# A two-block attention kernel: the opening written in a new order, weights stored without a gap, and more identity products between TensorE's first tasks

## The chip, the cores and the metric

The kernel runs on the eight cores of one Trainium2 chip, which are two dies of four cores. Each core works alone on four of the 32 images; nothing passes between cores. The time is the device time in microseconds of one launch, and that is the time of the slowest core. Names of engines: TensorE (PE, with its weight loads as PEld), VectorE (DVE), ScalarE (ACT), GpSimd (POOL) and SyncE (SP, whose queue issues all the transfers here). TensorE's clock has two levels, 1.2 and 2.4 GHz; the profile gives the granted clock as a share of the upper one, 0.50 or 1.00.

## What is computed

Two blocks of the same kind, one behind the other, on images of 128 channels and 32 x 32 pixels. They differ in the number of groups of the normalisation (32, then 8) and in their weights. Cut from the reference:

```python
def group_norm(x, w, b):
    xg = x.reshape(B, GROUPS, C // GROUPS, H, W)
    mu = xg.mean(axis=(2, 3, 4), keepdims=True)
    var = xg.var(axis=(2, 3, 4), keepdims=True)
    xn = ((xg - mu) * jax.lax.rsqrt(var + EPS)).reshape(B, C, H, W)
    return xn * w[None, :, None, None] + b[None, :, None, None]

hn = group_norm(x, gn_w, gn_b)
q = conv1x1(hn, wq, bq).reshape(B, C, H * W)
k = conv1x1(hn, wk, bk).reshape(B, C, H * W)
v = conv1x1(hn, wv, bv).reshape(B, C, H * W)
attn = jax.nn.softmax(jnp.einsum('bci,bcj->bij', q, k) * C ** -0.5, axis=-1)
o = jnp.einsum('bcj,bij->bci', v, attn).reshape(B, C, H, W)
return x + conv1x1(o, wo, bo)
```

## The kernel before

Work is float32 throughout; operands of the large products are split into a high and a low part (`split`), and a product is three matmuls on them (`split_product`). The weights are folded first: the query and key matrices into one (`g_t`), the value and output matrices into one (`ext_t`, with two more columns for bk), so that an image needs one projection for its queries and one for its values. For block 0 the fold (`setup`) happens in the opening, for block 1 behind slot 4 of step 1 (`SECOND_SETUP`).

The 1024 tokens of an image are eight tiles of 128. For each tile there are scores (six matmuls of 512 columns), a row maximum on VectorE that also adds a row term (`maxima`, L985), an exponential with its sum on ScalarE (`exponentials`, L559), a reciprocal, and a division on GpSimd or ScalarE (`divide`). Then probabilities are transposed (`transposes`, L766: eight transposes for a slot, in two halves), their high part is copied by ScalarE (`high_probs`, L550), their low part made by VectorE (`low_probs`, L1002), and `products` (six matmuls) add them to the output in `ps_out`. Tile n is the tile n mod 8 of step n // 8, so that tiles 0 to 7 belong to image 0 and tile 11 is the fourth of image 1.

There are eight steps (four images in each of two blocks), and a step has eight slots. In slot s of step a stand the scores of tile 8a + s, the transposes of a slot and the products for the transposes of the slot before. Image a's transposes begin in slot 6 of step a. Meanwhile the front of the next image is made: two averages over groups (`average`, a mean product and a variance product of one column each), statistics and normalisation, and five projections q0, q1 (two halves of the queries) and v0, v1, v2 (pieces of three, three and two value tiles). Where each of them stands is set by three tables: `BEHIND_SCORES`, `BEHIND_TRANSPOSES` and `AT_END`, by step and slot. `ORDER` is the list of these uses in TensorE's order; every wait on a bank counts in it (`use`, `emptied_before`).

The front of image 0 and step 0 form the opening, in which each engine's order is written out by hand: the functions `front` and `opening` of each engine. Image 0's first 128 queries (`qa`) are projected ahead of the other 384 (`q0`). In the opening, `ps_out` and `ps_trans` serve as further banks (`OPENING_BANK`, `scores_banks`). Each engine works in its own order and waits on semaphores; TensorE stands where its next matmul waits.

`warm` (L623) issues identity products on TensorE whose result nobody reads: a product with the 128 x 128 identity, two instructions each. `WARM` gives their numbers at five places among the first tasks. The fold of block 0 waits for the weights (`weights_loaded`, one transfer of 256 KB in pieces of 512 B, as a gap of `PAD` = 2 columns stands ahead of each matrix) and for `bk_placed`, two copies by GpSimd into that gap.

## Time and profile before

| | |
|---|---|
| median of 3 runs | 288.34 us (287.81 to 289.21) |
| the profiled execution | 288.75 us |
| its span, slowest core (core 2) | 287.0 us |
| spans of the eight cores | 284.5 to 287.0 us |
| busy on core 2: TensorE, VectorE, ScalarE, GpSimd | 278.0, 222.5, 209.7, 72.3 us |

The span reaches from the first to the last instruction of a core; what lies between it and the time of the execution is the launch. All the times in the rows are microseconds from the start of that core's span. TensorE's matmuls are pipelined and their ends are modelled, so the start of a row is surer than its end, and a busy share of 97% doesn't say that it works at full speed: at the lower clock the same work is busy for longer. What it waits for stands in brackets at a row's end, with the time that it stood idle and what ended that.

### The profile page before, as it was taken

The numbers are of one execution on the slowest core, as the hardware profiler recorded it, in microseconds if no ns is written. First come the engines' busy times: TensorE is split into PE (matmuls) and PEld (weight loads), VectorE is DVE, ScalarE is ACT, GpSimd is POOL, SyncE is SP. The second block draws the span as 40 slices with busy tenths as digits, with TensorE's granted clock in tenths as the row PEclk, the third lists the DMA queues.
The fourth block names the chain that finished last, engine by engine and source line by source line (L and its number), as shares of the span: only waits on it lengthen the run. The fifth ranks groups of instructions, "written<-read, shape, count | busy, mean of one in ns | idle before, by whom it ended". The sixth has DMA issues, their size and how long they took to land.

```text
span 287.0 us, 4357 instructions; the slowest of 8 cores (284.5 to 287.0 us)
## 1 busy us (share of the span) xinstructions
PE 278.0 (97%) x1537; PEld 234.5 (82%) x1537; DVE 222.5 (78%) x489; ACT 209.7 (73%) x350; POOL 72.3 (25%) x84
## 2 busy tenths in 40 slices
PE   6899899999999999999999999999999999999995
PEld 6787678888888888888888888888888888888883
DVE  2579869969797878977798788978888796877663
ACT  1336687788678887698867887699867887777841
POOL 4508910450026200451006400351004500111000
PEclk9579999999999999999999999999999999999999
DMA  4800000000000000000000000000100010000100
GB/s 122 244 0 3 0 0 2 1 0 2 0 2 2 0 0 0 2 0 3 1 0 2 0 0 0 2 0 2 74 1 2 0 73 0 2 0 0 76 37 37
DMA packets 2661, 5.00 MB, mean 17 GB/s; under 512 B 336, under 2 KB 1360, under 8 KB 2640
## 3 DMA queue, kind: packets, MB, share of 16 engines
q1 hardware_dynamic: 2640, 4.73, 5.0%
q8 instruction: 12, 0.20, 0.3%
q14 instruction: 9, 0.07, 0.1%
HBM read 2.63 MB, written 2.10 MB: 16 GB/s over the span
## 4 chain that ended last, share of the span: by engine, by line
PE 88%; DVE 4%; ACT 4%; DMA 2%; issue 1%; SPq 0%; DVEq 0%
PE ps_trans L766 17%; PE ps_out L645 11%; PE ps_out L647 10%; PE ps_out L646 10%; PE ps_scores L736 9%; PE ps_scores L737 9%; PE ps_scores L739 9%; PE ps_front L680 4%; DMA w_raw<-in_weights 2%; ACT probs L559 2%; DVE ps_scores L985 1%; PE ps_front L645 1%; PE ps_scores L766 1%; PE ps_front L647 1%; PE ps_front L646 1%
## 5 line engine op out<-in xcount | busy, mean ns | idle before, releaser
L550 ACT ACTIVATE probs_t_high<-ps_trans 128x512 fp32r<-128x512 f32 x120 | 65.1, 596 | 28.5 <-PE ps_trans L766 26.4
L985 DVE CUSTOM_DVE_ANT_0 ps_scores<-ps_scores,row_term 128x1024 f32<-128x1024 f32 x62 | 76.1, 1228 | 9.0 <-PE ps_scores L739 7.4
L1002 DVE TENSOR_TENSOR probs_t_low<-ps_trans,probs_t_high 128x512 fp32r<-128x512 f32 x120 | 77.1, 684 | 7.0 <-ACT probs_t_high L550 6.0
L559 ACT ACTIVATE probs<-ps_scores,neg_max 128x1024 f32<-128x1024 f32 x62 | 69.5, 1121 | 6.9 <-DVE neg_max L985 6.9
L766 PE MATMUL ps_trans<-identity,probs 128*128 128x128 f32 x480 | 62.3, 273 | 0.9 <-ACT probs L559 0.9
L766 PEld LDWEIGHTS ps_trans<-identity,probs 128*128 128x128 f32 x480 | 55.6, 140 | 8.2 <-POOL probs L428 1.3
L645 PE MATMUL ps_out<-probs_t_high,v_high 128*128 128x512 f32 x128 | 55.9, 437 | 0.0
L736 PE MATMUL ps_scores<-hn_s_high,g_high 128*128 128x512 f32 x122 | 50.1, 411 | 0.6 <-ACT probs L559 0.6
L647 PE MATMUL ps_out<-probs_t_high,v_low 128*128 128x512 f32 x128 | 50.4, 394 | 0.0
L646 PE MATMUL ps_out<-probs_t_low,v_high 128*128 128x512 f32 x128 | 50.2, 392 | 0.0
L737 PE MATMUL ps_scores<-hn_s_low,g_high 128*128 128x512 f32 x122 | 48.1, 395 | 0.0
L428 POOL TENSOR_SCALAR probs<-probs,inv_sum 128x1024 f32<-128x1024 f32 x28 | 31.5, 1127 | 54.7 <-DVE inv_sum L993 54.5
L566 ACT ACTIVATE probs<-probs,inv_sum 128x1024 f32<-128x1024 f32 x36 | 41.3, 1146 | 0.5 <-DVE inv_sum L993 0.5
L739 PE MATMUL ps_scores<-hn_s_high,g_low 128*128 128x512 f32 x122 | 37.8, 391 | 0.0
L422 POOL TENSOR_TENSOR rstd<-var_eps,minus_half 128x1 f32<-128x1 f32 x8 | 4.4, 555 | 113.5 <-DVE var_eps L898 113.5
L647 PEld LDWEIGHTS ps_out<-probs_t_high,v_low 128*128 128x128 f32 x128 | 24.0, 188 | 5.7
L736 PEld LDWEIGHTS ps_scores<-hn_s_high,g_high 128*128 128x128 f32 x122 | 23.3, 191 | 5.2 <-ACT probs L559 1.0
L645 PEld LDWEIGHTS ps_out<-probs_t_high,v_high 128*128 128x128 f32 x128 | 24.2, 189 | 3.7 <-DVE probs_t_low L1002 0.5
L739 PEld LDWEIGHTS ps_scores<-hn_s_high,g_low 128*128 128x128 f32 x122 | 22.9, 188 | 5.2
L737 PEld LDWEIGHTS ps_scores<-hn_s_low,g_high 128*128 128x128 f32 x122 | 23.1, 190 | 4.4
L646 PEld LDWEIGHTS ps_out<-probs_t_low,v_high 128*128 128x128 f32 x128 | 24.3, 190 | 2.9
L454 POOL TENSOR_TENSOR hn_s_low<-hn,hn_s_high 128x512 fp32r<-128x512 f32 x15 | 19.5, 1297 | 14.8 <-ACT hn_s_high L514 14.7
(126 smaller groups left out, 285.9 us busy)
## 6 DMA issues: line engine op xcount, KB each, us to landing
image<-in_x SPq DMA_DIRECT2D x3, 512.0 KB, 9.3
out<-result SPq DMA_DIRECT2D x3, 512.0 KB, 3.1
image<-in_x SPq DMA_DIRECT2D x2, 256.0 KB, 3.3
w_raw<-in_weights SPq DMA_DIRECT2D x2, 256.0 KB, 7.2
out<-result SPq DMA_DIRECT2D x2, 256.0 KB, 2.0
column<-in_vectors SPq DMA_DIRECT2D x1, 6.0 KB, 3.5
```

Of the source, the lines that this page charges most:

```text
L550: act.activation(probs_t[slot % 2][HIGH][:, part], trans_banks(slot, now)[:, part], ACT.Copy) \
L559: act.activation(probs[parity][:, tile, :], scores_banks(a, tile)[:, :], ACT.Exp, scale=-1.0, bias=neg_max[parity][:, tile:tile + 1], accu ...
L566: act.activation(probs[parity][:, tile, :], probs[parity][:, tile, :], ACT.Copy, scale=inv_sum[parity][:, tile:tile + 1]).then_inc(act_div ...
L645: pe.matmul(ps, stationary[HIGH], moving[HIGH], start=start, stop=False)
L646: pe.matmul(ps, stationary[HIGH], moving[LOW], start=False, stop=False)
L647: return pe.matmul(ps, stationary[LOW], moving[HIGH], start=False, stop=stop)
L736: pe.matmul(ps, queries[HIGH], hn_split[parity][HIGH][:, keys], start=True, stop=False)
L737: pe.matmul(ps, queries[HIGH], hn_split[parity][LOW][:, keys], start=False, stop=False)
L739: mm = pe.matmul(ps, queries[LOW], hn_split[parity][HIGH][:, keys], start=False, stop=True)
L766: mm = pe.transpose(trans_banks(slot, now)[:, at:at + P], probs[parity][:, 4 * half + j, key:key + P], identity[:, :])
L985: dve.tensor_tensor_reduce(out=banks[:, :], in0=banks[:, :], in1=row_term[parity][:, tile:tile + 1].broadcast_to([P, N]), scale=-1.0, scal ...
L1002: dve.tensor_tensor(low_part[:, part], trans_banks(slot, now)[:, part], high_part[:, part].bitcast(F32), ALU.subtract).then_inc(trans_empt ...
```

## The change

The tables `FIRST_FRONT` and the opening's entries of `BEHIND_SCORES` and `AT_END` go; the opening now reaches up to the third slot of step 1 (slots 0 to 2), and the loop over slots of step 1 starts at slot 3 (`FIRST_SLOT`). Each engine's `front` and `opening` become one hand-written `opening(zero, one, two)`; transposes, their copies and their low parts can be placed by halves. The weights lie without a gap and come in two transfers for each block, the score weights ahead of the vectors; bk's two columns are a matmul of their own instead of GpSimd's copies. ScalarE instead of VectorE evicts the folded value matrix (`setup_ext`). The value pieces of images 0 and 1 wait for the normalised image alone, not for its low part (`HN_READY`). The projections use other banks in the opening.

```diff
-WARM = (9, 2, 0, 2, 0)
+WARM = (10, 5, 2, 9)
+FIRST_SLOT = 3
...
-            sp.dma_start(column[:, :], vectors).then_inc(vectors_loaded, 16)
-            sp.dma_start(w_raw[0][:, :, PAD:PAD + C], weights[0]).then_inc(weights_loaded[0], 16)
+            sp.dma_start(w_raw[0][:, 0:2, :], weights[0][:, 0:2, :]).then_inc(score_weights_loaded[0], 16)
+            sp.dma_start(column[:, :], vectors).then_inc(vectors_loaded, 16)
+            sp.dma_start(w_raw[0][:, 2:4, :], weights[0][:, 2:4, :]).then_inc(value_weights_loaded[0], 16)
             sp.dma_start(image[1][:, :], images[1]).then_inc(image_loaded[1], 16)
...
+            def fold_scores(l):
+                pe.wait_ge(score_weights_loaded[l], 16)
+                scores_, _ = setup_banks(l)
+                pe.matmul(scores_[:, 0:C], matrix(l, "q"), matrix(l, "k"), start=True, stop=True)
+                pe.wait_ge(vectors_loaded, 16)
+                pe.matmul(scores_[:, EXT:EXT + 1], matrix(l, "k"), vector(l, "bq"), start=True, stop=True)
+                pe.matmul(scores_[:, C:EXT], matrix(l, "q"), vector(l, "bk").broadcast_to([P, EXT - C]),
+                          start=True, stop=True).then_inc(setup_pe, 1)
+            def fold_values(l):
+                pe.wait_ge(value_weights_loaded[l], 16)
...
+            def opening(zero, one, two):
+                pe.wait_ge(consts_made, IDENTITY_MADE)
+                warm(WARM[0])
+                pe.wait_ge(consts_made, CONSTS)
+                average("mean", 0)
+                warm(WARM[1])
+                average("var", 0)
+                warm(WARM[2])
+                fold_scores(0)
+                fold_values(0)
+                warm(WARM[3])
+                project("qa", 0)
+                project("v0", 0)
+                project("q0", 0)
+                scores_of_half(0, 0, 0, 0)
+                project("q1", 0)
+                scores_of_half(0, 0, 0, 1).then_inc(scores_ready, 1)
+                average("mean", 1)
+                scores(1, 0, 0, 1)
+                average("var", 1)
+                scores(2, 0, 0, 2)
...
+                project("v0", 1)
+                scores(6, 0, 0, 6)
+                project("q0", 1)
+                scores(7, 0, 0, 7)
+                transposes_half(0, 0, 6, one, 0)
+                transposes_half(0, 0, 6, one, 1)
+                project("v1", 1)
+                scores(8, 1, 1, 0)
+                transposes_half(0, 0, 7, one, 0)
+                transposes_half(0, 0, 7, one, 1)
+                project("v2", 1)
+                scores(9, 1, 1, 1)
+                products(0, 0, 7)
+                average("mean", 2)
+                scores(10, 1, 1, 2)
+                transposes_half(1, 1, 0, two, 0)
+                transposes_half(1, 1, 0, two, 1)
+                products(1, 1, 0)
+                project("q1", 1)
...
+            def opening(zero, one, two):
+                statistics(0, zero)
+                spreads(0)
+                variance(0)
+                gain_and_shift(0, 0)
+                setup_biases(0)
+                first_normalised(zero.source, FIRST_PARTS[0])
+                setup_low(0)
+                first_low_hn(0, FIRST_PARTS[0])
...
```

The first place is the head of TensorE's program, from the first identity products to the first projection. `ps_scores<-identity` are identity products, `mean_var` and `spread` the mean and the variance product, `w_raw` and `column` the fold, and the rows that write `ps_front` from `hn_s` the projection qa. Before:

```order
L623 MATMUL ps_scores<-identity 128x128 x9
L659 MATMUL ps_front<-mean_var,averager 128x1
L623 MATMUL ps_scores<-identity 128x128 x2
L659 MATMUL ps_out<-spread,averager 128x1
L634 MATMUL ps_scores<-w_raw 128x130
L635 MATMUL ps_scores<-column,w_raw 128x1
L637 MATMUL ps_scores<-w_raw 128x128
L638 MATMUL ps_scores<-column 128x1
L640 MATMUL ps_scores<-column,w_raw 128x1
L623 MATMUL ps_scores<-identity 128x128 x2
L645 MATMUL ps_front<-hn_s_high,g_t_high 128x128
```

The same place now, from the group behind the mean product on:

```order
L644 MATMUL ps_scores<-identity 128x128 x5
L685 MATMUL ps_out<-spread,averager 128x1
L644 MATMUL ps_scores<-identity 128x128 x2
L653 MATMUL ps_scores<-w_raw 128x128
L655 MATMUL ps_scores<-column,w_raw 128x1
L656 MATMUL ps_scores<-column,w_raw 128x2
L663 MATMUL ps_scores<-w_raw 128x128
L664 MATMUL ps_scores<-column 128x1
L666 MATMUL ps_scores<-column,w_raw 128x1
L644 MATMUL ps_scores<-identity 128x128 x9
L671 MATMUL ps_front<-hn_s_high,g_t_high 128x128
```

The fold has one instruction more (L656, for bk), two identity products stand ahead of it and nine behind it; ten instead of nine open the program, ahead of the rows shown.

The second place is on TensorE too, behind the scores of tile 6, where image 0's probabilities are first transposed. `probs0` are image 0's probabilities, `hn_s1` and `g1` image 1's normalised image and queries. Before:

```order
L739 MATMUL ps_scores0<-hn_s0_high,g0_low 128x512 x2
L645 MATMUL ps_out<-hn_s1_high,g_t0_high 128x512
L646 MATMUL ps_out<-hn_s1_low,g_t0_high 128x512
L647 MATMUL ps_out<-hn_s1_high,g_t0_low 128x512
L766 MATMUL ps_trans<-identity,probs0 128x128 x8
L736 MATMUL ps_scores1<-hn_s0_high,g0_high 128x512
L737 MATMUL ps_scores1<-hn_s0_low,g0_high 128x512
L736 MATMUL ps_scores1<-hn_s0_high,g0_high 128x512
L737 MATMUL ps_scores1<-hn_s0_low,g0_high 128x512
L739 MATMUL ps_scores1<-hn_s0_high,g0_low 128x512 x2
L680 MATMUL ps_front<-ext_t0,hn1 128x130 x3
L766 MATMUL ps_trans<-identity,probs0 128x128 x8
```

Now, from the projection q0 of image 1 on:

```order
L673 MATMUL ps_front<-hn_s1_high,g_t0_low 128x512
L755 MATMUL ps_scores1<-hn_s0_high,g0_high 128x512
L756 MATMUL ps_scores1<-hn_s0_low,g0_high 128x512
L755 MATMUL ps_scores1<-hn_s0_high,g0_high 128x512
L756 MATMUL ps_scores1<-hn_s0_low,g0_high 128x512
L758 MATMUL ps_scores1<-hn_s0_high,g0_low 128x512 x2
L785 MATMUL ps_trans<-identity,probs0 128x128 x8
L716 MATMUL ps_front<-ext_t0,hn1 128x130 x3
L755 MATMUL ps_scores0<-hn_s1_high,g1_high 128x512
L756 MATMUL ps_scores0<-hn_s1_low,g1_high 128x512
L755 MATMUL ps_scores0<-hn_s1_high,g1_high 128x512
L756 MATMUL ps_scores0<-hn_s1_low,g1_high 128x512
```

The first eight transposes moved behind the scores of tile 7, and between them and the next eight now stand a value piece of image 1 and the scores of tile 8, image 1's first.

The third place is VectorE's queue from the low part of qa to the first maximum (`neg_max0`). `g0_low` is the low part of image 0's queries, `v0_low` that of its values, `bn` the statistics of image 1. Before:

```order
L957 SCALAR_TENSOR_TENSOR g0_low<-ps_front,g_bias0,g0_high 128x128
L868 BN_STATS bn<-image1 128x6
L957 SCALAR_TENSOR_TENSOR g0_low<-ps_out,g_bias0,g0_high 128x384
L868 BN_STATS bn<-image1 128x6
L875 BN_AGGR mean_var<-bn 128x2
L933 TENSOR_SCALAR row_term0<-ps_trans,r_bias0 128x3
L985 ISA ps_scores0,neg_max0<-ps_scores0,row_term0 128x1024
```

Now:

```order
L1017 SCALAR_TENSOR_TENSOR g0_low<-ps_front,g_bias0,g0_high 128x128
L923 BN_STATS bn<-image1 128x6
L990 TENSOR_SCALAR row_term0<-ps_trans,r_bias0 128x3
L923 BN_STATS bn<-image1 128x6
L930 BN_AGGR mean_var<-bn 128x2
L999 TENSOR_TENSOR v0_low<-ps_trans,v0_high 128x384
L1017 SCALAR_TENSOR_TENSOR g0_low<-ps_out,g_bias0,g0_high 128x384
L1017 SCALAR_TENSOR_TENSOR g0_low<-ps_front,g_bias0,g0_high 128x512
L942 TENSOR_TENSOR mean_off<-mean_var,ps_out 128x1
L943 TENSOR_SCALAR neg_mean<-ps_out 128x1
L945 SCALAR_TENSOR_TENSOR spread<-mean_off,mean_var 128x1
L1027 ISA ps_scores0,neg_max0<-ps_scores0,row_term0 128x1024
```

The low parts of the first value piece and of the second half of the queries, and image 1's spread, moved ahead of the first maximum; the low part of q0 moved behind both statistics of image 1.

## Rows read from the trace of the kernel before

**Rows 1.** The page: span of the slowest core, and busy time of each engine.

```profile
span 287.0 us, 4357 instructions; the slowest of 8 cores (284.5 to 287.0 us)
...
PE 278.0 (97%) x1537; PEld 234.5 (82%) x1537; DVE 222.5 (78%) x489; ACT 209.7 (73%) x350; POOL 72.3 (25%) x84
```

**Rows 2.** The list of cores: span and mean granted clock, core 6.

```profile
core 6: 286.6 us, clock 1.000
```

**Rows 3.** Timeline (start, duration, engine, line, operation): tile 11's first product, cores 2, 6.

```profile
50.77 0.40 PE L736 MATMUL ps_scores<-hn_s_high,g_high 128*128 128x512 f32 x1
...
50.25 0.39 PE L736 MATMUL ps_scores<-hn_s_high,g_high 128*128 128x512 f32 x1
```

**Rows 4.** Core 2 by stretches: length, busy PE, PEld, DVE, ACT, POOL, clock, DMA.

```profile
17.70:50.77 33.07, 31.06 (x167) 25.21 (x165) 27.80 (x65) 23.37 (x41) 13.91 (x14) 0.99 0.00 1
8.35:18.60 10.25, 10.05 (x35) 8.69 (x36) 6.08 (x19) 2.81 (x6) 3.47 (x3) 0.50 0.44 137
```

**Rows 5.** Timeline of core 2, from the mean product to the scores of tile 1.

```profile
5.91 0.35 PE L659 MATMUL ps_front<-mean_var,averager 128*128 128x1 f32 x2 [0.31 <-DVE mean_var L875]
...
6.13 0.69 PE L623 MATMUL ps_scores<-identity 128*128 128x128 f32 x4
...
6.76 0.38 PE L659 MATMUL ps_out<-spread,averager 128*128 128x1 f32 x2
7.26 0.16 DVE L898 TENSOR_SCALAR var_eps<-ps_out 128x1 f32<-128x1 f32 x1 [0.55 <-PE ps_out L659]
7.50 0.56 POOL L422 TENSOR_TENSOR rstd<-var_eps,minus_half 128x1 f32<-128x1 f32 x1 [1.80 <-DVE var_eps L898]
...
8.33 0.80 PE L634 MATMUL ps_scores<-w_raw 128*128 128x130 f32 x2 [1.18 <-DMA w_raw<-in_weights]
...
10.04 0.15 DVE L907 TENSOR_TENSOR gain<-rstd,column 128x1 f32<-128x1 f32 x1
...
11.89 0.44 PE L645 MATMUL ps_front<-hn_s_high,g_t_high 128*128 128x128 f32 x1 [0.20 <-issue]
...
17.70 0.63 PE L736 MATMUL ps_scores<-hn_s_high,g_high 128*128 128x512 f32 x1
```

**Rows 6.** Timeline of core 6's TensorE: mean product, identity products behind it, qa.

```profile
6.53 0.56 PE L659 MATMUL ps_front<-mean_var,averager 128*128 128x1 f32 x2 [0.44 <-DVE mean_var L875]
6.95 1.20 PE L623 MATMUL ps_scores<-identity 128*128 128x128 f32 x4
...
12.12 0.45 PE L645 MATMUL ps_front<-hn_s_high,g_t_high 128*128 128x128 f32 x1 [0.19 <-issue]
```

**Rows 7.** Timeline of core 2: TensorE's waits between tiles 5 and 11.

```profile
28.02 0.50 PE L736 MATMUL ps_scores<-hn_s_high,g_high 128*128 128x512 f32 x1 [0.56 <-ACT probs L559]
...
31.44 1.06 PE L766 MATMUL ps_trans<-identity,probs 128*128 128x128 f32 x8 [0.90 <-ACT probs L559]
...
49.08 0.35 PE L659 MATMUL ps_front<-mean_var,averager 128*128 128x1 f32 x2 [0.35 <-DVE v_low L942]
```

**Rows 8.** The chain of work that ended last (start, duration): eight transposes, full clock.

```profile
52.32 0.87 PE ps_trans L766 x8
```

**Rows 9.** Timeline of core 2 at full clock: where the next task starts.

```profile
42.89 0.83 PE L680 MATMUL ps_front<-ext_t,hn 128*128 128x130 f32 x6
...
43.56 1.04 PE L766 MATMUL ps_trans<-identity,probs 128*128 128x128 f32 x8
...
54.64 0.40 PE L736 MATMUL ps_scores<-hn_s_high,g_high 128*128 128x512 f32 x1
...
56.03 1.03 PE L766 MATMUL ps_trans<-identity,probs 128*128 128x128 f32 x8
...
58.29 0.39 PE L634 MATMUL ps_front<-w_raw 128*128 128x130 f32 x2
...
59.33 0.48 PE L736 MATMUL ps_scores<-hn_s_high,g_high 128*128 128x512 f32 x1
```

**Rows 10.** The transfer of block 0's weights on core 2: its issue and its landing.

```profile
L374 SPq DMA_DIRECT2D w_raw<-in_weights x1: 622/622/622, 2.2 to 2.2; - x1
...
DMA to landing us min/median/max: 6.1/6.1/6.1
```

More of the change, by code:

```diff
@@ L92, in front_order @@
 def front_order():
-    order = [(0, name) for name in FIRST_FRONT] + list(IN_OPENING)
+    order = [(0, "mean"), (0, "var")] + list(IN_OPENING)
     for a in range(1, STEPS):
@@ L590, in step @@
+                divide(8, 1, 0)
             def step(a, parity, before, now, after):
-                if a == 0:
-                    opening(after)
-                    return
-                for slot in range(TILES):
+                for slot in slots(a):
                     if made_before(a, slot):
@@ L789, in products, with opening @@
                 mm.then_inc(pv_done, 1)
-            def opening(after):
-                def score(tile):
-                    scores(tile, 0, 0, tile)
-                score(1)
+            def opening(zero, one, two):
+                pe.wait_ge(consts_made, IDENTITY_MADE)
[14 more added lines that the diff above has]
+                scores_of_half(0, 0, 0, 1).then_inc(scores_ready, 1)
@@ L819, in make @@
                         project(item[1], item[0])
-                if a == 0:
-                    opening(after)
-                    return
-                for slot in range(TILES):
+                for slot in slots(a):
                     if now:
@@ L1042, in opening @@
[L1042 to L1043 removed]
+                statistics_of_half(2, two, 0)
+                maxima(6, 0, 0, 6)
+                row_terms("v0", 1)
+                low_values("v0", 1)
                 low("q0", 1)
[L1045 to L1050 removed]
+                maxima(7, 0, 0, 7)
+                low_probs_half(0, 6, one, 0)
@@ L1052, in step @@
+                reciprocals(9, 1, 1)
             def step(a, parity, before, now, after):
-                if a == 0:
-                    opening(after)
-                    return
-                for slot in range(TILES):
+                for slot in slots(a):
                     since = slot - 1 - late(a) if after else None
-                    if since == 1:
+                    if since == 1 and a > 1:
                         spreads(a + 1)
```

392 lines of the change are left out of this document (206 added, 186 removed).

## Prediction

> **What bounds the kernel now.** I read the shares of busy time first: TensorE is at 97% and the other engines are well below it [rows 1], so after the opening only fewer or shorter TensorE instructions could shorten the kernel. The opening is another matter. The cores' spans go from 284.5 us upwards; the slowest, core 2, needs 287.0 and core 6 needs 286.6 [rows 1, 2]. The time of the kernel is that of the slowest core. Next I looked up where the scores of tile 11 (image 1, slot 3 of step 1) begin, since from there on the two programs issue nearly the same work: 50.77 us on core 2 and 50.25 on core 6 [rows 3]. From there to the end it is 287.0 - 50.77 = 236.2 and 286.6 - 50.25 = 236.4. So what is behind tile 11 lasts 236.3 us whatever went before, and the whole difference between cores is made in the opening. Every microsecond by which tile 11 moves counts in full, provided that it moves on the slowest core.
>
> The profiled execution took 288.75 us: 287.0 of span and 1.75 around it. It is 0.4 above the median of 288.34.
>
> Two things cost time ahead of tile 11. First the clock: on core 2 the granted clock is 0.50, the lower level, from 8.35 to 18.60 [rows 4]. Just before it fell, TensorE had stood for 1.18 us waiting for the weights' transfer [rows 5]. Core 6 is worse than its record says: its mean clock is 1.000, but four instructions of two identity products take 1.20 us there and 0.69 on core 2 [rows 5, 6], so it ran at the lower level there. Second the hand-offs: between the scores of tile 1 (17.70) and of tile 11 (50.77) lie 33.07 us [rows 4, 5], in which TensorE waits twice for exponentials and, at image 2's mean product, for the low part of a value piece [rows 7].
>
> **The head, up to the first projection (qa).** The change issues the score weights ahead of the vectors and puts 10, 5, 2 and 9 identity products where 9, 2, 0 and 2 stood: 13 more. An identity product is two instructions; eight transposes, of the same shape, take 0.87 us at full clock [rows 8], or 0.109 each. Worked for core 2: the mean product starts at 5.91 and the next group at 6.13 [rows 5]; five products are 10 x 0.109 = 1.09, so the variance product starts at 7.22 where it started at 6.76. That is a loss of 0.46, because the two products of before were hidden behind VectorE's spread. Behind it 0.22, then two products of 0.44: the fold of the weights can start at 7.88. In step 1 the five fold products take 58.29 to 59.33, 1.04 at full clock [rows 9]; the sixth, for bk, adds about a seventh of that, 0.14. They end at 9.06, the nine products take 18 x 0.109 = 1.96, and qa starts at 11.0. Before it was 11.89 [rows 5].
>
> The nine products are on the path: the inputs of qa are there earlier. The variance product's reader came 0.50 after it, the power 0.24 after that and lasted 0.56 [rows 5]; from 7.22 this gives 8.5. Gain and shift follow at once, as they now stand ahead of the fold's evictions on VectorE. Before, gain began at 10.04 and qa at 11.89 [rows 5], so what lies between takes 1.85 at most, and the inputs of qa are there by 10.4. The last 0.6 is the price of keeping the engine busy.
>
> On core 6 the mean product is at 6.53 [rows 6]; the same 5.1 us behind it give 11.6, where 12.12 was. So the head by itself returns 0.9 on core 2 and 0.5 on core 6, at full clock.
>
> The transfer is not shown in its new form. Before, the weights were issued at 2.2 and landed 6.1 later, at 8.3 [rows 10]. At worst they land then, and the fold starts 0.45 later than worked out; at best they are there by 7.88 and cost nothing. I take the second, because the part now needed first is half the bytes and is issued one transfer earlier. The value weights have until 8.4. SP's extra issues push back image 1 by some 0.4, and its statistics are read only after 12. For the weights the Trainium skill speaks against a gain from the contiguous form: "DMA: Bandwidth & Descriptors", section Specifications, puts the smallest transfer at full rate at 512 B, and the pieces of before have that size; by it the landing stays, and the sum becomes 0.45 more.
>
> **From qa to the scores of tile 1.** Before, 5.81 us on core 2, at the lower clock. TensorE's own work there at full clock is 3.85 (qa 0.33, v0 0.67, q0 0.53, the two halves of tile 0 and q1 0.70 each, one mean product 0.22, by the spacings of [rows 8, 9], a projection of 128 or 384 tokens at its share of 0.70); that is the lower bound, 5.81 the upper. I take 4.3, nearer to the lower, since the clock is the full one. The 0.45 above it is a wait: the mean product of image 1 now goes to the bank that q0 used, and VectorE empties it as the seventh instruction from qa's low part on, behind both statistics of image 1. Tile 1 then starts at 15.3 on core 2 (17.70 before) and 15.9 on core 6.
>
> **From tile 1 to tile 11.** One slot with scores, transposes and products takes 54.64 to 58.29, 3.65 us [rows 9]. Ahead of tile 11 stand four such sets, six further score tiles of 1.39 (54.64 to 56.03) and one further set of transposes of 0.87: 14.6 + 8.3 + 0.9 = 23.8. Three value pieces of three tiles at 0.67 (42.89 to 43.56), two of two at 0.45, two projections of 0.70 and two mean or variance products of 0.22 add 4.8. The floor is 28.6. Before it took 33.07, of which 0.7 was q1, now ahead of tile 1, and about 0.4 the last of the lower clock: 32.0 is the other bound. VectorE is busy for 27.80 us in that stretch [rows 4], so it does not forbid the floor, but it has little room. The named waits of 0.56, 0.90 and 0.35 [rows 7] go if the order does what it says: the first transposes now stand behind the scores of tile 7, when six exponentials and four divisions are over, and the value pieces of image 1 stand where their bank has been emptied. What is late next is VectorE's chain of maxima and low parts. Of the 3.4 between the bounds those rows name 1.8; I take 30.2, so that they go and the rest stays.
>
> **The sum.** Slowest is again a core with a late mean, as core 6: 11.6 + 4.3 + 30.2 = 46.1 at tile 11, 236.3 to the end, 1.75 around it: 284.2. Against 288.75 that is 4.5 less. The profiled run stood 0.4 above its median, so I forecast **284.0**. On core 2's head with the lower bounds everywhere it is 11.0 + 3.85 + 28.6 + 236.3 + 1.75 = 281.5. Block 1's fold gains the sixth product, 0.14; its eviction moves from VectorE to ScalarE, which waits there for transposes. The rest of the tail I cost at nothing, TensorE covering it.
>
> **The rivals.**
> *The clock rises late on the slowest core.* Core 6 shows that it can: its second group of products still ran at half speed [rows 6]. With twice 0.109 the five products take 1.04 more, the two 0.4, the fold 0.3 or more; tile 11 is 1.8 later: 285.9. If the nine are caught as well, another 2.0: 287.9. For it: one core in eight did so before. Against it: ten products in a row, and five more behind the mean, leave less time in which the engine stands. 22% for the first, 4% for the second. By the Trainium skill this rival would be the rule: "TensorE: Matmul & The Clock Gate", section "What's actually happening", says that the moment of the rise differs between runs of one kernel and is not a matter of how many products are issued. By it the thirteen products don't bring the rise forward on every core, and 285.9 is the time to expect; the trace agrees in so far as two cores with the same program are at different levels at 6.5 us.
> *The order saves nothing.* VectorE's in-order queue becomes the one that waits, and tile 1 to tile 11 takes 32.0 as before: 286.0. For it: 27.80 busy of 33. Against it: its idle time before was beside TensorE's waits, and both go together. 14%.
> *Slower.* One core stays at the lower clock through the whole opening, with 13 more products ahead of qa. Then qa is 3.8 later than worked out, and until about 20 us TensorE loses another 2.2 in scores: 284.2 + 6.0 = 290.2. It is slower than before from the point where the lower clock lasts past 19 us. 5%.
> *It doesn't do what it says.* The weights land no earlier: 0.45 more, inside the forecast's own range.
>
> **How the numbers follow.** The forecast has 55%, with 282.0 to 285.3 as its own range. Faster by over 0.5% (about what a measurement of this kernel can tell from no change) means under 286.9: forecast, the first form of the late clock and the order that saves nothing, 86% with some of their upper ends taken off. Within 0.5%: 9%. Slower: 5%. The range from 282.0 to 286.9 leaves out the lower bounds met on every core and the two worst clock cases.
>
> **What would show it.** Granted clock 1.00 from about 6 us to the end on every core; qa at 10.6 to 11.6; scores of tile 1 at 15 to 16; tile 11 at 44 to 46; 236.3 behind it. A fold that waits for a transfer refutes the weights' term. A core that has half clock behind 9 us makes the first rival. TensorE waits of a microsecond between tiles 4 and 10, ended by VectorE, make the second. A tail of more than 236.8 would make the whole method wrong.

## The result and the profile after

The changed kernel takes 286.66 us (median of 20 executions, 285.85 and up) against 288.35 for the kernel before: a ratio of 0.9949, interval 0.9933 to 0.9964. The forecast was 284.0. The time lies inside the range of 282.0 to 286.9, but the gain is 1.7 us where 4.3 were forecast. The profiled execution took 287.24. Executions that a disturbed die made longer (up to 321.7 us) are left out of all ratios, and of the time of the last run of the kernel before.

The list of cores, which answers to [rows 2]:

```profile
core 0: 284.0 us, clock 0.987
...
core 2: 283.2 us, clock 0.988
core 3: 284.4 us, clock 0.990
core 4: 285.2 us, clock 0.984
core 5: 285.4 us, clock 0.984
core 6: 283.1 us, clock 0.989
```

No core has a mean clock of 1. Before, a mean of 0.987 was explained by 0.50 in the opening. Here it is something else, as the clock of the page's 40 slices shows: the eights do not stand at the start but in the fourth and fifth slice (a slice is 7.1 us), and once more near the end, in the 34th.

```profile
PE 278.9 (98%) x1567; PEld 238.0 (83%) x1567; DVE 222.5 (78%) x487; ACT 210.1 (74%) x352; POOL 70.9 (25%) x82
...
PEclk9998899999999999999999999999999998999999
```

By stretches on core 5, the slowest (stretch: length, busy PE, PEld, DVE, ACT, POOL with instructions, granted clock, DMA share, GB/s):

```profile
16.63:22.72 6.09, 6.09 (x35) 5.23 (x35) 5.78 (x19) 3.49 (x6) 2.55 (x4) 1.00 0.01 4
22.72:36.91 14.19, 14.19 (x72) 12.38 (x71) 12.92 (x32) 11.53 (x23) 10.79 (x11) 0.81 0.00 0
36.91:47.16 10.25, 10.25 (x60) 8.67 (x58) 8.09 (x17) 7.89 (x14) 0.49 (x1) 1.00 0.01 2
47.16:231.00 183.84, 183.67 (x1040) 156.01 (x1039) 150.71 (x331) 147.87 (x246) 47.74 (x48) 1.00 0.01 4
232.10:242.52 10.42, 10.42 (x54) 8.99 (x53) 6.27 (x15) 7.07 (x13) 0.00 (x0) 0.81 0.06 25
```

For 14.19 us the granted clock is 0.81, a level between the two that the prediction knew, with TensorE busy without a gap ahead of it and in it. In this execution all eight cores have such a stretch, of 13.6 to 15.1 us: on cores 4 to 7 from about 22.5 on, on cores 0 to 3 from about 28.4 on. Cores 4 and 5 alone have a second one, the last row. It is not so in every execution. In 18 executions of this comparison, cores 4 to 7 have a mean clock of 0.992 or less each time; of cores 0 to 3 all four are at 0.990 or less in two executions, two of them in eight, and none in eight.

What it costs can be read from the distance of products of one shape, first in the stretch, then behind it (timeline of core 5; the last two rows are tile 11, which answers to [rows 3]):

```profile
23.70 0.43 PE L755 MATMUL ps_trans<-hn_s_high,g_high 128*128 128x512 f32 x1
23.97 0.43 PE L756 MATMUL ps_trans<-hn_s_low,g_high 128*128 128x512 f32 x1
24.23 0.43 PE L755 MATMUL ps_trans<-hn_s_high,g_high 128*128 128x512 f32 x1
...
47.16 0.40 PE L755 MATMUL ps_scores<-hn_s_high,g_high 128*128 128x512 f32 x1
47.39 0.39 PE L756 MATMUL ps_scores<-hn_s_low,g_high 128*128 128x512 f32 x1
```

A product comes every 0.26 to 0.27 us instead of 0.23: some 15% more. 14.19 us at that pace hold work for about 12.4, so the stretch costs 1.6 to 1.9 us, as an estimate from these distances.

The second thing to see is the head of core 5, which answers to [rows 5]:

```profile
6.31 0.42 PE L685 MATMUL ps_front<-mean_var,averager 128*128 128x1 f32 x2
6.60 1.44 PE L644 MATMUL ps_scores<-identity 128*128 128x128 f32 x10
7.87 0.28 PE L685 MATMUL ps_out<-spread,averager 128*128 128x1 f32 x2
8.02 0.69 PE L644 MATMUL ps_scores<-identity 128*128 128x128 f32 x4
8.54 0.39 PE L653 MATMUL ps_scores<-w_raw 128*128 128x128 f32 x2
...
9.80 2.25 PE L644 MATMUL ps_scores<-identity 128*128 128x128 f32 x18
11.81 0.30 PE L671 MATMUL ps_front<-hn_s_high,g_t_high 128*128 128x128 f32 x1
...
12.93 0.91 PE L716 MATMUL ps_trans<-ext_t,hn 128*128 128x130 f32 x6 [0.59 <-DVE b_out L917]
```

qa starts at 11.81 and no fold waits for a transfer. But the first value piece stands for 0.59 us behind VectorE. It is the only wait that the list of TensorE's waits shows between 10 and 50 us.

The sum of the prediction against this core: qa 11.6, measured 11.81; from there to tile 1 4.3, measured 4.82 (tile 1 at 16.63); to tile 11 30.2, measured 30.53; tail 236.3, measured 238.2; around the span 1.75, measured 1.8. That is 3.1 more in all, nearly two thirds of it in the tail.

### The profile page after: what moved, and what is told of

It reads as the page before. It is cut to its first block, busy times and chain, and to the rows that moved or that the text cites. A ratio compares the mean times of both kernels' runs of the same rounds, so it can differ in the third digit from the quotient of the medians.

```text
span 285.4 us, 4418 instructions; the slowest of 8 cores (283.1 to 285.4 us)
## 1 busy us (share of the span) xinstructions
PE 278.9 (98%) x1567; PEld 238.0 (83%) x1567; DVE 222.5 (78%) x487; ACT 210.1 (74%) x352; POOL 70.9 (25%) x82
## 4 chain that ended last, share of the span: by engine, by line
PE 96%; DVE 1%; issue 1%; POOL 0%; POOLq 0%; DVEq 0%
PE ps_trans L785 19%; PE ps_out L671 11%; PE ps_out L673 10%; PE ps_out L672 10%; PE ps_scores L755 10%; PE ps_scores L756 10%; PE ps_scores L758 10%; PE ps_front L716 5%; PE ps_scores L644 2%; PE ps_front L673 1%; PE ps_front L672 1%; PE ps_front L671 1%; PE ps_scores L785 1%; DVE hn L970 1%; PE ps_front L685 1%
## 5 line engine op out<-in xcount | busy, mean ns | idle before, releaser
L785 PEld LDWEIGHTS ps_trans<-identity,probs 128*128 128x128 f32 x480 | 56.4, 141 | 7.3
```

The source lines that it names most:

```text
L785: mm = pe.transpose(trans_banks(slot, now)[:, at:at + P], probs[parity][:, 4 * half + j, key:key + P], identity[:, :])
```

## The experiments

Each set of kernels ran on one chip, one kernel after the other, with the kernel before among them (288.0 to 288.3 in every set). There are five sets, A to E; the measurement of the section above is called the first comparison. By the record, A and D ran on the chip numbered 0, B on 1, C and E on 7.

**The changed kernel again (sets B, C, D and E).** No edit.

> The changed kernel itself, on the same chip as the runs beside it. If the 0.81 belongs to this program: on at least one die all four cores show 0.81 for 13 to 15 us from some moment between 22 and 29 us, tile 1 to tile 11 takes 30.5 there and 28.9 on cores without it, time 285.9 to 287.3. If it belonged to the chip of the first comparison only: 1.00 on all cores, tile 11 at 45 to 46.2, time 284.4 to 284.9, and then the run with a pause has shown nothing.

> The changed kernel once more, beside the three below. It shows whether this chip is one that goes to 0.81. If so: 0.81 for 13 to 15 us beginning between 22 and 29 us on at least one die, tile 1 to tile 11 30.5 there, 285.9 to 287.3. If not: 1.00 throughout, tile 11 at 45 to 46.2 and 284.3 to 284.9, as in the last run of it.

> The changed kernel beside the three below. On a chip with 0.81: 9 to 15 us of it from 22 to 29 us on, 285.4 to 287. On one without: 284.3 to 284.9, and then the three below can say nothing on 0.81.

> The changed kernel. On a chip with 0.81: 9 to 15 us of it from 22 to 29 us on, 285.4 to 287. Without: 284.2 to 284.9.

Measured: 284.50 in set B (ratio to the kernel before 0.9873, 0.9852 to 0.9894), 285.79 in C (0.9918, 0.9891 to 0.9945), 284.43 in D (0.9873, 0.9833 to 0.9914), 284.65 in E (0.9883, 0.9828 to 0.9938). In B, D and E the mean clock of every core is 0.998 or more, with no 0.81. In C all eight cores have it, for 15.2 us on cores 0 to 3 and 9.1 to 9.3 on cores 4 to 7, and no core's mean is above 0.994 in any execution. Stretches of core 1 in set C, then of core 5 in set B from tile 1 to tile 11:

```profile
16.59:25.45 8.86, 8.86 (x49) 7.58 (x49) 8.49 (x24) 5.84 (x11) 5.30 (x7) 1.00 0.01 3
25.45:40.69 15.24, 15.24 (x79) 13.31 (x79) 13.73 (x34) 11.96 (x22) 8.54 (x8) 0.81 0.00 1
40.69:47.27 6.58, 6.58 (x38) 5.51 (x38) 4.57 (x10) 5.11 (x10) 0.00 (x0) 1.00 0.00 1
```

```profile
16.62:45.56 28.94, 28.88 (x162) 24.48 (x162) 26.43 (x66) 22.73 (x41) 13.86 (x14) 1.00 0.01 2
```

The same program takes 30.68 us from tile 1 to tile 11 with the stretch and 28.94 without, TensorE being busy throughout in both: 1.74 us for 15.24 us of 0.81. So the level does not come with the program alone; the same instructions have it in some sets and not in others. It does not come with the chip alone either, if its number tells: C and E, half an hour apart, bear the same one.

The kernel before may have had the level too in set C. In 7 of its 11 executions there, cores among 4 to 7 show mean clocks of 0.983 to 0.986, 0.989 to 0.992 or 0.996. In the executions of the other sets that go into the ratios it shows no mean but 0.982, 0.987 or 0.988, 0.993 or 0.994, and 0.998 and up. No trace was taken of those of set C, so that this was 0.81 is not shown; its time there, 288.09, is that of the other sets.

**Quiet operands (sets A and C).**

```diff
-dve.tensor_tensor(gain[:, :], rstd[:, :], vector(block, "gamma"), ALU.mult).then_inc(norm_ready, 1)
+if f < 2:
+    dve.tensor_tensor(gain[:, :], rstd[:, :], rstd[:, :], ALU.subtract).then_inc(norm_ready, 1)
+else:
+    dve.tensor_tensor(gain[:, :], rstd[:, :], vector(block, "gamma"), ALU.mult).then_inc(norm_ready, 1)
```

> The changed kernel, with the gain of images 0 and 1 in block 0 made zero (so their normalised values are beta alone and the maths of these two steps is left out); every instruction stays and has its shape, only what TensorE multiplies in the opening hardly varies. Theory (the opening draws so much at once that a die is brought to 13/16 of its clock, and that cost depends on the operands): no stretch of 0.81 ahead of 50 us on any core; tile 11 begins at 44.0 to 45.3 (46.6 to 47.9 in the changed kernel's profile, less 2.55 to 2.83), and the tail stays 236.4, or 238.3 where a later stretch of 0.81 still comes; cores without one then span 280.4 to 281.7; the time is 282.3 to 284.5. Rival A (the level follows the number of instructions, not what they multiply): 0.81 for 14 us at 22 to 28 us as in the changed kernel, 286.7. Rival B (0.81 is a label and the time is lost elsewhere): the 0.81 goes, tile 11 stays at 46.6 to 47.9, 286 to 287.

> The changed kernel with the gain of images 0 and 1 in block 0 made zero (the maths of these two steps is left out, all instructions stay), beside the changed kernel on one chip. On a chip without 0.81 it must take what the changed kernel takes, 284.3 to 285, and the operands cost nothing by themselves. On a chip with 0.81 in the changed kernel: if it depends on what TensorE multiplies, 1.00 ahead of 50 us and 284.5 to 285; if only on the instructions, 0.81 as in the changed kernel and 286 to 287.

Measured: 284.86 in set A (0.9884, 0.9868 to 0.9899), 284.50 in C (0.9880, 0.9857 to 0.9902), where the changed kernel took 285.79. The gain is zero here, so the kernel leaves out the normalisation of images 0 and 1 in block 0. The same stretch on core 2 in set C, first of the changed kernel, then with quiet operands:

```profile
25.12:40.36 15.24, 15.24 (x78) 13.27 (x77) 13.56 (x37) 12.30 (x23) 9.25 (x9) 0.81 0.00 1
```

```profile
25.12:40.36 15.24, 15.18 (x86) 12.77 (x85) 14.98 (x38) 13.43 (x25) 8.52 (x8) 1.00 0.00 1
```

On the same chip the same instructions in the same order keep the full clock when what they multiply hardly varies, and the time is then that of sets B, D and E. All four executions of the changed kernel have the lower means there, and none of the four with quiet operands. The 0.81 depends on the operands; what TensorE draws was not measured. This is the decisive run: it rules out that the loss is a wait, and that 0.81 would be no more than a label. The run of set A had no changed kernel beside it and shows nothing by itself.

**A pause (sets A and C).**

```diff
 project("v2", 0)
+pe.wait_ge(exp_done, 2)
 scores(3, 0, 0, 3)
```

> The changed kernel with one wait more: TensorE starts the scores of tile 3 only when two exponentials are over. In the changed kernel's trace (core 2) tile 3 starts at 20.16 and the second exponential ends at 21.03, so TensorE stands for about 0.95 us there. If an unbroken run of TensorE is what brings the 0.81, a pause ahead of it removes the stretch or puts it off: with it gone tile 11 is at 44.8 to 46, time 283.5 to 285; partly gone (one die only) 286. If a pause of a microsecond is too small to matter, 0.81 stays with 14 us and the pause is paid on top: tile 11 0.5 to 0.95 later than 46.6 to 47.9, time 287 to 287.7.

> The changed kernel with the pause ahead of tile 3 (two exponentials over), now beside the changed kernel on one chip. On a chip without 0.81 the pause is a plain cost: TensorE's wait of 0.7 to 0.95, of which 0.5 to 0.9 reaches the end: 284.9 to 285.4 beside 284.5. On a chip with 0.81 in the changed kernel: if an unbroken run brings it, no 0.81 here and 285.2, 1 to 1.5 less than the changed kernel; if it is the load as a whole, 0.81 here too and 286.5 to 287.7.

Measured: 285.23 in set A, with no 0.81 (0.9897, 0.9881 to 0.9913); 286.94 in C (0.9963, 0.9942 to 0.9984), 1.15 more than the changed kernel beside it. Set A made the pause look like a cure. Set C shows that it is none (list of cores, then core 2 by stretches):

```profile
core 0: 283.0 us, clock 1.000
core 1: 281.9 us, clock 1.000
core 2: 284.3 us, clock 0.990
core 3: 284.7 us, clock 0.990
```

```profile
29.66:44.90 15.24, 15.24 (x82) 13.46 (x81) 12.02 (x30) 11.35 (x22) 4.05 (x4) 0.81 0.01 1
```

A rest of 0.7 us (TensorE's wait in the trace) puts the stretch off from 25.1 to 29.7 us on core 2, and in this execution two cores are spared; the others pay both, though on cores 4 to 7 the stretch now lasts 4.6 to 7.5 us only. Cores 0 and 1 go without while 2 and 3 of their die have it, so it needn't take a whole die; two cores of that die keep a mean of 0.998 and up in four of the eight executions. Without control on the same chip the run of set A would have been misread. Where there is no 0.81, the pause is a plain cost: tile 1 to tile 11 takes 29.56 in set A, 0.6 more than 28.94.

**Old numbers of identity products in the new order (sets A and D).**

```diff
-WARM = (10, 5, 2, 9)
+WARM = (9, 2, 0, 2)
```

> The changed kernel with the identity products of the kernel before (9, 2, 0 and 2). Theory A (the products cause the 0.81: they bring all cores to full clock early, and the opening then runs too long at full load): the granted clock falls to 0.50 on most cores between 8 and 18 us as before, there is no 0.81 behind it, qa is at 10.3 to 11.9, tile 1 at 15.5 to 17.5, tile 11 at 43.5 to 45.5 on cores with the early rise and 46 on the worst, time 283.5 to 285. Theory B (the closed-up order causes it, without waits from 16 us on): 0.81 for about 14 us still comes at 22 to 30 us and costs 2.7; tile 11 at 46 to 48.5, time 286 to 288. Theory C (the products were not needed at all): the clock stays full with fewer of them and qa is 1 to 2 us earlier than in the changed kernel.

> The changed kernel with 9, 2, 0 and 2 identity products. If the order brings the 0.81: a stretch of it on at least one die, beginning 8 to 12 us behind tile 1 of its early cores, 285.5 to 287.5, more than its 284.05 to 286.3 of the earlier run. If the products are needed as well, since the cores then start at different moments and at different levels: no 0.81, single cores with 0.50 ahead of 18 us, time as in the earlier run.

Measured: 285.95 in A (284.05 to 286.27; 0.9916, 0.9883 to 0.9949), 285.18 in D (two executions, 284.12 and 286.24; 0.9899, 0.9804 to 0.9995). The list of cores shows why it scatters, and the head of core 3 and core 7 what differs:

```profile
core 1: 284.2 us, clock 0.999
...
core 3: 279.1 us, clock 0.999
core 4: 281.6 us, clock 0.992
...
core 7: 284.4 us, clock 1.000
```

```profile
5.78 0.69 PE L644 MATMUL ps_scores<-identity 128*128 128x128 f32 x4
...
6.66 0.47 PE L653 MATMUL ps_scores<-w_raw 128*128 128x128 f32 x2
...
9.43 0.30 PE L671 MATMUL ps_front<-hn_s_high,g_t_high 128*128 128x128 f32 x1 [0.74 <-DVE g_t_low L901]
...
6.88 1.20 PE L644 MATMUL ps_scores<-identity 128*128 128x128 f32 x4
...
11.60 0.45 PE L671 MATMUL ps_front<-hn_s_high,g_t_high 128*128 128x128 f32 x1
```

Four of eight cores have qa at 9.4 to 9.8 and end at 279.1 to 279.5, two to three us ahead of the changed kernel's 281.2 to 282.9 in sets B, D and E. Cores 4 and 5 have 0.50 from 10.4 to 14.1. Cores 1 and 7 run at the lower level far into the opening (1.20 us for the four instructions that take 0.69 on core 3, whatever their record says), reach tile 1 only at 18.6 and 18.8, and set the time. In set D, where both kernels ran on one chip, three cores go without any lower level and end at 279.5 to 279.9, against 281.5 to 282.4 for the changed kernel. So the thirteen products, with what hangs on them, cost such a core some 2 us, 1.6 of it at qa (9.95 against 11.55 on average), and buy that none falls behind. The fall to 0.50 that theory A expects is there, and worse than its 46 at tile 11 (47.7 and 48.0); theory C, that the products are not needed, holds for four cores and is refuted by the other four. Set D's changed kernel had no 0.81 and set A held none, so on the 0.81 these runs decide nothing.

**More products in the old order (sets A, D and E).**

```diff
-WARM = (9, 2, 0, 2, 0)
+WARM = (10, 5, 2, 9, 0)
```

> The kernel before with the changed kernel's identity products (10, 5, 2 and 9). Theory A (the products cause the 0.81): full clock from 6 us, a stretch of 0.81 of about 14 us beginning between 20 and 30 us on most cores, tile 11 no earlier than 48, time 287.5 to 289. Theory B (the order causes it): full clock from 6 us on and no 0.81, since this order still has its waits; qa at 11.2 to 12.4, tile 1 at 15.5 to 17, tile 11 at 47.5 to 49, time 285.5 to 287. Further rival: the products don't raise the clock reliably; one core has 0.50 until 18 us with a qa later than 13, time 289 to 291.

> The kernel before with 10, 5, 2 and 9 identity products. If the products bring the 0.81: 9 to 15 us of it on at least one die beginning between 22 and 30 us, tile 1 to tile 11 33 to 34.4 there, 287 to 288.2. If the closed-up order is needed: 1.00 behind the rise on all cores, 32.64 from tile 1 to tile 11 and 286.4 to 286.7, as in the earlier run of it.

> The kernel before with 10, 5, 2 and 9 identity products, beside the changed kernel. On a chip with 0.81 in the changed kernel: if the products are enough to bring it, 0.81 here too, tile 1 to tile 11 33 to 34.4 on those cores and 287 to 288.2; if the closed-up order is needed, 1.00 behind the rise, 32.64 and 286.4 to 287. On a chip without: 286.4 to 287 again, which leaves it open.

Measured: 286.47 in A (0.9941, 0.9923 to 0.9959), 286.62 in D (0.9946, 0.9927 to 0.9965), 286.57 in E (0.9949, 0.9930 to 0.9969). No core falls to 0.50; qa is at 10.8 to 12.2; qa to tile 1 takes 3.6 and tile 1 to tile 11 32.6, on every core. So at full clock the products alone return 1.7 us by taking the lower level away. The other 2.0 to 284.5 are the new order, its transfers and its hand-offs: 3.6 + 32.6 = 36.2 becomes 4.82 + 28.94 = 33.76, and some 0.4 of that is given back elsewhere. No set with 0.81 held this kernel.

**The kernel before, profiled beside these (set D).** No edit.

> The kernel before, profiled on the chip of the runs beside it. If the 0.81 is brought by the change: none on any core, tile 1 to tile 11 32.6, 287.3 to 288.9. If it has it as well on such a chip: a stretch of 0.81 that begins later than 25 us, shorter than in the changed kernel, with tile 1 to tile 11 above 33 on those cores.

Measured: 288.28 in the execution that was profiled, with 0.50 between 8.7 and 17.5 us on most cores and no 0.81; since the changed kernel had none in that set either, it leaves open whether the old order would have it elsewhere, as the means of set C suggest.

**VectorE's first part ahead of two copies (set B).**

```diff
-setup_biases(0)
 first_normalised(zero.source, FIRST_PARTS[0])
+setup_biases(0)
```

> The changed kernel, with VectorE's first normalised part (128 columns) put ahead of its two small copies of the fold (g_bias, ext_t). In the changed kernel (core 0) VectorE's part starts at 9.44, 0.05 behind GpSimd's of the same image at 9.39, and takes 0.79; the second part takes 1.51, beside GpSimd's low part. In the run with the old product counts it started 0.06 ahead of GpSimd's, and the two parts took 0.34 and 0.47. Theory (GpSimd's instruction holds VectorE's up once it has started first): here the parts take 0.34 to 0.4 and 0.5 to 0.8, the low part for qa is ready 0.4 earlier, but qa still stands behind the nine products (11.2 to 12.4); the wait of 0.6 at the first value piece goes, qa to tile 1 takes 4.2 to 4.4 in place of 4.82; time 0.4 to 0.6 under that of the changed kernel run beside it. Rival (the length is that of the transfer-heavy stretch or of the operation itself): 0.79 and 1.51 stay, qa to tile 1 stays 4.8, no change of time.

Measured: 284.00 against 284.50 (ratios 0.9857, 0.9838 to 0.9876, and 0.9873). Core 0 of the changed kernel in the first comparison, VectorE's rows and then GpSimd's:

```profile
9.44 0.79 DVE L970 TENSOR_SCALAR hn<-image,gain,shift 128x128 f32<-128x128 f32 x1
...
10.96 1.51 DVE L970 TENSOR_SCALAR hn<-image,gain,shift 128x384 f32<-128x384 f32 x1
...
9.39 0.76 POOL L440 TENSOR_SCALAR hn<-image,gain,shift 128x512 f32<-128x512 f32 x1 [0.64 <-DVE shift L964]
10.14 0.76 POOL L446 TENSOR_SCALAR hn_s_high<-image,gain,shift 128x512 fp32r<-128x512 f32 x1
10.98 1.27 POOL L458 TENSOR_TENSOR hn_s_low<-hn,hn_s_high 128x512 fp32r<-128x512 f32 x1
```

The same with the two lines exchanged:

```profile
8.85 0.35 DVE L970 TENSOR_SCALAR hn<-image,gain,shift 128x128 f32<-128x128 f32 x1
...
9.81 0.47 DVE L970 TENSOR_SCALAR hn<-image,gain,shift 128x384 f32<-128x384 f32 x1
...
8.92 0.83 POOL L440 TENSOR_SCALAR hn<-image,gain,shift 128x512 f32<-128x512 f32 x1 [0.64 <-DVE shift L964]
9.74 1.01 POOL L446 TENSOR_SCALAR hn_s_high<-image,gain,shift 128x512 fp32r<-128x512 f32 x1
10.84 1.45 POOL L458 TENSOR_TENSOR hn_s_low<-hn,hn_s_high 128x512 fp32r<-128x512 f32 x1
```

In the first case VectorE starts 0.05 us behind GpSimd and its instruction lasts until GpSimd's is over; the second part, started within 0.02 us of GpSimd's low part, takes 1.51. In the second case VectorE is 0.07 ahead and the two parts take 0.35 and 0.47, while GpSimd's three grow from 0.76 to 0.83, from 0.76 to 1.01 and from 1.27 to 1.45. qa to tile 1 falls from 4.82 to 4.38 on all cores, the wait of 0.59 is gone, and the time falls by 0.5. This was expected in size and place. By the Trainium skill, "SBUF — State Buffer", section "Who interferes with whom", the engine that issues first holds the ports that VectorE in its two-port modes shares with GpSimd for the whole instruction while the other waits; the first pair of rows agrees. That the order of starts decides is not shown for the second part. It takes 1.51 beside GpSimd's low part, within 0.02 us of its start; and it takes 0.47 beside GpSimd's high part, though it starts 0.07 behind that one (9.81 and 9.74). So which instruction of GpSimd stands beside it is a rival that no run separates.

**Fewer products ahead of the fold (set B).**

```diff
-WARM = (10, 5, 2, 9)
+WARM = (10, 2, 0, 9)
```

> The changed kernel with 10, 2, 0 and 9 identity products: the five ahead of the variance product become two, the two ahead of the fold none, the nine ahead of qa stay. Theory (the products ahead of the variance product and the fold delay qa twice: once by their own length, and once because the fold's evictions then come behind gain and shift and let GpSimd start first): var 0.65 earlier, fold 1.1 earlier, VectorE's first parts take 0.34 and 0.47, qa at 10.0 to 10.6 on cores with an early mean and 11.3 on the late ones, qa to tile 1 4.4, time 1 to 1.5 under the changed kernel's beside it. Rival A (these seven hold the clock): on one core or more the granted clock is 0.50 from 8 or 10 us on, its tile 1 at 17 or later, time as in the run with 9, 2, 0 and 2 (286). Rival B (the products were free, hidden behind other waits): qa as before at 11.2 to 12.4.

Measured: 283.02, from 282.71 to 286.36 in four executions (0.9847, 0.9789 to 0.9904). qa at 10.2 to 10.8 on seven cores and 4.37 to tile 1, as the theory has it; three executions gain 1.3 to 1.8 us against 284.50, and in the fourth core 3 is down to a mean clock of 0.988 and ends at 284.5. Both the theory and its rival A are in this run: the seven products cost, and it seems that they hold the clock. A mean of 0.988 is what a stretch of 0.50 gave before; this execution was not profiled, so the stretch itself is not shown.

**Three edits together (set B), and two of them (set C).** The exchange of lines and WARM = (10, 5, 2, 5), first with the pause, then without.

> The changed kernel with three edits together: VectorE's first normalised part ahead of the two small copies, the pause ahead of tile 3, and five identity products ahead of qa in place of nine. If the three causes add up: qa 0.5 to 0.87 earlier than 11.2 to 12.4, qa to tile 1 4.3, tile 1 to tile 11 29.5, no 0.81, tile 11 at 44.7 to 45.9 and a time of 283.4 to 284.3, under the 285.2 of the pause alone. If the four products fewer let the clock fall on a core: 0.50 there between 10 and 14 us, tile 11 at 47 on it, 286. If the pause was sized by the later start (it waits for exponentials, and these move with the rest): 0.81 comes back on a die, 285.5.

> The changed kernel with VectorE's first normalised part ahead of the two copies and five identity products ahead of qa in place of nine, without the pause. On a chip without 0.81: qa 10.2 to 11.1 and 4.38 to tile 1 as with the pause, tile 1 to tile 11 28.8, tile 11 at 43.4 to 44.3, spans 279.9 to 281.2, time 282.7 to 283.1, 1.5 under the changed kernel and the shortest of all whose clock holds. If the four products held the clock: one core with 0.50 between 10 and 14 us, 285.5 to 286.5 in some of the runs, as happened once with 10, 2, 0 and 9. On a chip with 0.81: 1.7 to 2 more.

Measured: 283.67 with the pause in set B (0.9841, 0.9824 to 0.9859); 284.73 without it in set C (0.9882, 0.9859 to 0.9906), where the changed kernel took 285.79. qa is at 10.1 to 11.3 and tile 1 4.38 later; no core falls to 0.50 in the profiled executions. In set C all cores still have 0.81, for 8 to 15 us from 22.8 on. Without the pause it is 1.06 us under the changed kernel and 3.4 under the kernel before on one chip; it was not run in a set without 0.81.

## Why the prediction was right or wrong, by its steps

**The step that failed** is the one that the forecast names first under what would show it: granted clock 1.00 from about 6 us to the end on every core. The sum had full clock in every term, and the rivals knew only a late rise from the lower level. The run has a level of 0.81 in the opening, and cores 4 and 5 a second time at 232 us. Set C against quiet operands shows its whole price: 285.79 against 284.50, 1.3 us. In the profiled execution of the first comparison it was more, since two cores had it twice. By the Trainium skill, "TensorE: Matmul & The Clock Gate", section "Seeing it yourself", a peak-current limit brings a die to 13/16 of the clock once three of its cores run dense products, and all-zero operands don't trip it. The level of 0.81 and the run with quiet operands agree. The same page says that it is held while the load lasts, and there the traces differ: in set C it ends after 9.1 to 15.2 us, and TensorE then is as busy as before at 1.00 until its work ends. What sets it off in some sets and not in others, and whether the products or the closed-up order bring it, stays open: no set with 0.81 held the old order with more products, or the new one with the old numbers. The new one with four products fewer had it in set C, and the means of the kernel before in that set suggest that neither is needed.

**The tail.** 236.3 holds where the clock does and the last transfer is short: 236.4 to 236.5 on cores 2, 3, 6 and 7 of the first comparison. The 238.2 of core 5 has two parts: against the same tiles in set B it loses 1.2 us over the second stretch; and its last transfer lasts 3.0 us from its issue to the end (282.42 to 285.4), where core 2 has 2.4 (280.81 to 283.2). Before, the tail lay between 236.2 and 236.7 on all cores. The forecast named 236.8 as the mark beyond which its method would be wrong. Adding a constant tail was off by these two parts, and the mark is passed without 0.81 too: in set B the tails are 236.5 to 237.1, with last transfers of 2.5 to 3.1. The list of TensorE's waits behind tile 11 is empty on core 2 before and on cores 2 and 5 after, so no wait came or went there. Why the last transfer varies was not tried.

**The head.** Its terms came nearly as worked out: the variance product 1.34 behind the mean on core 0 (predicted 1.31) and 1.56 on core 5, whose first products still ran at the lower level, the fold 0.67 behind that (0.66), 1.26 for the fold (1.18), and 2.01 for the nine products (1.96). The fold never waited: in the run with old product numbers it even started at 6.66, so the score weights had landed 1.6 us earlier than in [rows 10]. The worst case of 0.45 is thereby refuted. Whether the form, the half size or the earlier issue brings it wasn't separated, so it doesn't tell against the 512 B that the prediction takes from the Trainium skill. That the inputs of qa are there at most 1.85 after gain begins, by 10.4 on core 2, was wrong: on core 5 gain began at 9.18 and they were there at 11.35, 2.17 later, as VectorE's first part took 0.79 beside GpSimd's. So the nine products cost 0.46 there, not 0.6.

**From qa to tile 1,** 4.82 where 4.3 was taken. The allowance of 0.45 was for a wait at image 1's mean product; that is 0.14 (16.27 to 16.41). The wait of 0.59 at the first value piece was not foreseen. It comes from VectorE's row for the second part, 1.51 us instead of 0.47. The fold was moved back by seven products, and the two copies of its results, which VectorE makes between the shift and its first part, came later: on core 5 they begin 0.24 behind the start of the shift (9.38 to 9.62), and 0.14 behind it (8.64 to 8.78) on core 0 of the run without the seven, where the second part takes 0.47.

**From tile 1 to tile 11,** 28.94 at full clock where 30.2 was taken, 0.3 above the floor of 28.6. All three named waits went, and no wait of VectorE came in their place: the rival that the order saves nothing is refuted, and the mechanism was right with its size too small by 1.3.

**The rival of a late clock** (285.9) is near the median by number and not by cause. The late rise did happen: the ten instructions behind the mean take 1.36 us on core 0, 2.05 on core 3 and 1.78 on core 7, and core 3 has qa at 12.43. So the rise still came at different moments in one execution, as the Trainium skill's rule in the prediction has it. But core 3 was not the slowest. In the repeats of sets B, D and E no core had 0.50 between 9 us and tile 11, so with thirteen more products the clock, once up, held. The slower rival, a core at 0.50 until 19 us, was not met either.

Without 0.81 the changed kernel takes 284.4 to 284.65, and 284.0 was forecast. That is not all merit: 0.5 too little from qa to tile 1 and, on the slowest cores of sets B, D and E, 0.7 to 1.2 too little for head and tail together stand against 1.3 too much in the middle; that the total is so near is in part luck.

## What to carry to other kernels

When a change takes waits away on all eight cores at once, the clock is a term of the sum: look for a level of 0.81 on a core, price it by the distance of equal products or beside an execution without it (here 1.74 us for 15.24 us of it), and have the kernel without the edit run beside it on the same chip, or a pause or an edit is credited with what the chip did. Products that keep the engine busy are an insurance, paid on every core and cashed on the slowest; put them where they don't push a neighbour's work behind another engine's. Look at the start times of VectorE and GpSimd where both read the same image: one VectorE instruction begun 0.12 us sooner behind the shift took two rows from 0.79 and 1.51 us to 0.35 and 0.47, and the kernel 0.5 us down.

## What the runs showed of the hardware

The same kernel was measured in five comparisons. The granted clock of 0.81 came on all cores in set C, on cores 4 to 7 and at times on others in the first comparison, and on none in three. With quiet operands it did not come, where the changed kernel beside had it. In the two traces of the changed kernel it ends after 9 to 15 us with TensorE fully busy on both sides of its end, and with the pause it took two cores of a die and spared the other two. With the clock down by 19%, the distance of 128x512 products was longer by some 15% only (0.23 to 0.265). And a record of 1.00 is no proof: on cores 1 and 7 of the run with old product numbers, four instructions took 1.20 us where 0.69 is full speed.
